# A merged attention and expert stage: bias on ScalarE, four PSUM banks for the last shared tiles, routing in five steps, and all expert weights split ahead of the routed stage

## The chip, the cores and the metric

The kernel runs on one core of a Trainium2 chip. The metric is the device time of one execution in microseconds (us), from launch to end. Three runs of the kernel before gave 1182.62, 1175.19 and 1180.13 us, with a median of 1180.13 us. The profiled execution is a fourth one.

## The reference

Four sequences of 1024 tokens, width 512, go through a cross-attention block and a mixture-of-experts block, each with a layer norm ahead and a residual sum behind. All is float32.

```python
def _L0_xcond_ref(query, key, value, tau, delta, Wq, bq, Wk, bk, Wv, bv, Wo, bo):
    q = _split_heads(query @ Wq.T + bq)          # 16 heads of 32; keys and values: 64 rows per sequence
    k = _split_heads(key @ Wk.T + bk)
    v = _split_heads(value @ Wv.T + bv)
    scores = jnp.einsum('bhqd,bhkd->bhqk', q, k)
    scores = scores * tau[:, :, None, None] + delta[:, None, None, :]
    scores = scores / jnp.sqrt(jnp.asarray(DK, scores.dtype))
    p_attn = jax.nn.softmax(scores, axis=-1)
    ...
    return x @ Wo.T + bo

def _L0_ffn_ref(x, gate_w, up_w, up_b, down_w, down_b, sh_up_w, sh_up_b, sh_down_w, sh_down_b):
    shared = jax.nn.silu(x @ sh_up_w + sh_up_b) @ sh_down_w + sh_down_b
    scores = jax.nn.softmax(xf @ gate_w.T, axis=-1)
    topk_w, topk_i = jax.lax.top_k(scores, 2)     # 8 experts, 2 per token, weights made to sum to 1
    ...
    h = jax.nn.silu(jnp.einsum('nd,edh->neh', xf, up_w) + up_b)
    ye = jnp.einsum('neh,ehd->ned', h, down_w) + down_b
    y = jnp.einsum('ned,ne->nd', ye, comb).reshape(b, s, d)
    return y + shared

x = x + _L0_xcond_ref(_layernorm(x), ctx_1024, ctx_1024, ...)
x = x + _L0_ffn_ref(_layernorm(x), ...)
```

## The kernel before

The 4096 tokens are 32 tiles of 128 tokens. Almost every float32 operand of TensorE (PE) is split into a float16 high part and a float16 low part, and a product is made of three float16 products (high by high, high by low, low by high). A block of 512 x 512 weights is thus 12 matmuls per tile. Three stretches follow each other.

**The prologue** loads x, the context and the attention weights, splits the weights and makes the keys and values.

**The merged stage** is one loop `for T in range(STEPS)` of 43 steps, written out once for each engine; every engine runs its instructions in the order in which they stand, and semaphores hold them together. In step T, tile T is in the middle of the attention (transposes of the probabilities, L1201 and L1207; probabilities by values, L1238; the output parts are divided and split by VectorE, DVE, L1023 to L1034), tile T-1 gets its output projection, its residual sum (L1014) and the second layer norm (L1040, `nhi` on ScalarE, ACT, L564, `nlo` on GpSimd, POOL, L703), tile T-2 its gate logits, and the scores of tile T+2, the queries (L502) and the first layer norm of tile T+9 (L748, L489, L609) are prepared. Ten steps behind (LAG = 10), tile s = T-10 goes through the shared expert: `up_shared` (four column groups, each a bias matmul of 3 rows, L1177, and 12 matmuls, L1182), a tanh on ACT (L579), three DVE operations (L1043, L1046, L1048) that end in `hidden_split`, the down product, and the sum with the residual (L1004, `y_done`). All of it uses one PSUM bank, `ffn_ps`. SyncE (SP) stores tile s-1 (`store_y`, L425), then loads tile s+1 (`load_shared`: a DMA transpose, L417, and the residual rows, L421).

Steps 10 to 34 also route, in five groups of 8, 8, 8, 4 and 4 tiles: shift logits, pick first, pick second, then weigh and place, all on DVE, with the steps in the tables `PICKED_AT` to `PLACED_AT`. `DISPATCH_AT` says in which step POOL dispatches a tile: it loads the tile's rows (L673), copies the routing data in (L681) and scatters the rows twice into `sorted_rows` (L685). `load_row(d+1)` waits until the scatters of tile d-1 have landed. Sixteen more scatters of padding rows (L723) end POOL's work.

The nine weight places (0 is the shared expert, 1 to 8 the routed ones) have eight chunks of 128 x 512 each. A chunk is loaded by SP (L406), its high part made by ACT (L574), its low part by DVE (L1057, counted by `wst_split`). One chunk per step goes in steps 0 to 15, two per step in steps 34 to 41, and the other 40 in the routed stage.

**The routed stage** has 39 slots of 256 rows. For each, PE makes 48 up and 24 down matmuls (L371), ACT the silu (L1329), DVE the split and the weighted sum (L1375, L1377, L1389), and POOL an adding scatter to the output (L1359). PE waits with `weights_there` until the slot's weights are split. The routed stage starts when every engine has left the merged stage.

## Time and profile before

| what | value |
|---|---|
| median of three runs | 1180.13 us |
| profiled execution | 1171.96 us, its span 1170.2 us |
| PE busy | 1024.7 us (88%) |
| DVE busy | 669.0 us (57%) |
| POOL busy | 519.4 us (44%) |
| ACT busy | 463.5 us (40%) |
| chunk loads, DMA | 72 of 256 KB |

The span is the time from the first to the last instruction; the profiled execution has 1.8 us around it. "Busy" counts instructions that run; an engine that waits isn't busy. In each row of a timeline the first number is the start and the second the duration, both in us from the span's start; a number in brackets at the end is how long the engine had been idle, with the instruction or DMA that ended the wait.

### The profile page before, as it was taken

The numbers are of one execution on the slowest core, as the hardware profiler recorded it, in microseconds if no ns is written. First come the engines' busy times: TensorE is split into PE (matmuls) and PEld (weight loads), VectorE is DVE, ScalarE is ACT, GpSimd is POOL, SyncE is SP. The second block draws the span as 40 slices with busy tenths as digits, with TensorE's granted clock in tenths as the row PEclk, the third lists the DMA queues.
The fourth block names the chain that finished last, engine by engine and source line by source line (L and its number), as shares of the span: only waits on it lengthen the run. The fifth ranks groups of instructions, "written<-read, shape, count | busy, mean of one in ns | idle before, by whom it ended". The sixth has DMA issues, their size and how long they took to land. (4 is left out here: it accounts for less than half of the span.)

```text
span 1170.2 us, 23449 instructions
## 1 busy us (share of the span) xinstructions
PE 1024.7 (88%) x8450; PEld 664.2 (57%) x8450; DVE 669.0 (57%) x1146; ACT 463.5 (40%) x705; POOL 519.4 (44%) x522
## 2 busy tenths in 40 slices
PE   3986888999899998999986566699999999999995
PEld 2443555665566665666553234466666666666663
DVE  6748786888776777556855533244444443333332
ACT  2454575655445544444421111233343342322221
POOL 4245575644466665655564445033223322333223
PEclk9988998999899999999998799799999999999998
DMA  9001322443445454445558678398998987666654
GB/s 330 13 10 64 109 97 85 127 111 125 125 139 164 150 142 126 149 129 154 147 191 261 204 240 268 84 154 148 141 163 144 142 158 126 96 107 106 104 93 54
DMA packets 184040, 160.31 MB, mean 137 GB/s; under 512 B 133494, under 2 KB 134009, under 8 KB 183804
## 3 DMA queue, kind: packets, MB, share of 16 engines
q1 hardware_dynamic: 161904, 106.65, 36.0%
q0 software_dynamic: 20192, 50.80, 20.0%
q8 instruction: 74, 1.21, 0.4%
q10 hardware_dynamic: 1836, 1.36, 0.4%
q14 instruction: 34, 0.28, 0.1%
HBM read 61.30 MB, written 68.64 MB: 111 GB/s over the span
## 5 line engine op out<-in xcount | busy, mean ns | idle before, releaser
L371 PE MATMUL psum<-arena 128*128 128x256 f16 (+2 forms) x3960 | 690.0, 334 | 62.9 <-DVE arena L1048 35.3
L371 PEld LDWEIGHTS psum<-arena 128*128 128x128 f16 (+1 forms) x3960 | 386.1, 99 | 331.0 <-issue 49.5
L1359 POOL DMA_INDIRECT out<-arena x78 | 125.6, 1611 | 313.6 <-DVE arena L1389 305.7
L1375 DVE CAST arena<-arena 128x512 f16<-128x512 f32 x78 | 33.3, 427 | 157.1 <-ACT arena L1329 157.1
L1340 ACT ACTIVATE arena<-arena 128x512 f32 x78 | 56.2, 722 | 147.7 <-DVE arena L1389 147.6
L1389 DVE SCALAR_TENSOR_TENSOR arena<-psum,arena 128x512 f32<-128x512 f32 x78 | 58.6, 751 | 96.0 <-PE psum L371 88.8
L1182 PE MATMUL psum<-arena 128*128 128x128 f16 x1536 | 112.8, 225 | 0.0
L1329 ACT ACTIVATE arena<-psum,small 128x256 f32<-128x256 f32 x156 | 65.6, 471 | 111.6 <-PE psum L371 111.6
L1182 PEld LDWEIGHTS psum<-arena 128*128 128x128 f16 x1536 | 90.2, 100 | 9.1
L621 POOL TENSOR_TENSOR arena<-arena 128x1024 f16<-128x1024 f32 x32 | 67.9, 2123 | 26.6 <-ACT arena L508 26.6
L615 POOL TENSOR_SCALAR small<-small 128x1 f32<-128x1 f32 x55 | 18.9, 344 | 135.6 <-DVE small L1019 102.0
L360 PE MATMUL psum<-small,arena 128*128 128x128 f16 x768 | 60.3, 223 | 20.0 <-POOL arena L609 19.7
L1095 PE MATMUL psum<-arena 128*128 128x256 f32 x256 | 71.6, 402 | 5.6 <-ACT arena L502 5.3
L685 POOL DMA_INDIRECT sorted_rows<-arena x64 | 64.8, 1012 | 18.8 <-issue 9.7
L360 PEld LDWEIGHTS psum<-small,arena 128*128 128x128 f16 x768 | 50.5, 100 | 38.1 <-issue 23.0
L1043 DVE SCALAR_TENSOR_TENSOR psum<-arena,psum 128x512 f32<-128x512 f32 x32 | 22.3, 697 | 73.9 <-ACT arena L579 73.9
L609 POOL TENSOR_TENSOR arena<-arena 128x512 f16<-128x512 f32 x32 | 38.4, 1203 | 46.5 <-ACT arena L489 46.5
L564 ACT ACTIVATE arena<-arena 128x512 f16<-128x512 f32 x32 | 20.1, 630 | 96.2 <-DVE arena L1040 96.2
L547 ACT ACTIVATE arena<-psum 128x1024 f16<-128x1024 f16 x32 | 32.7, 1021 | 62.8 <-PE psum L1201 62.8
L1177 PE MATMUL psum<-small,arena 3*128 3x128 bf16 x128 | 29.1, 227 | 30.5 <-DVE arena L1004 30.5
L1377 DVE TENSOR_TENSOR arena<-arena 128x512 f16<-128x512 f32 x78 | 54.0, 692 | 2.7
L754 DVE TENSOR_REDUCE small<-psum 128x16 f32<-128x1024 f32 x32 | 39.0, 1218 | 25.8 <-PE psum L1098 25.7
(174 smaller groups left out, 1288.1 us busy)
## 6 DMA issues: line engine op xcount, KB each, us to landing
arena<-in_ffn_w SPq DMA_DIRECT2D x72, 256.0 KB, 4.2
xrows<-arena SPq DMA_DIRECT2D x32, 512.0 KB, 2.9
arena<-in_x SPq DMA_DIRECT2D x56, 256.0 KB, 4.0
arena<-xrows SPq DMA_DIRECT2D x32, 256.0 KB, 4.4
out<-arena SPq DMA_DIRECT2D x32, 256.0 KB, 2.5
arena<-xrows POOLq DMA_DIRECT2D x32, 256.0 KB, 3.7
arena<-in_down_b SPq DMA_DIRECT2D x1, 2304.0 KB, 12.1
arena<-in_x SPq DMA_DIRECT2D x2, 1024.0 KB, 8.4
```

The costliest lines, as they stand in the source:

```text
L360: last = eng.transpose(d[:, h, k, :], src_hi_lo[:, h, k * P:(k + 1) * P], ident)
L371: last = eng.matmul(dst, lhs(a, k), rhs(c, k), start=(n == 0), stop=(n == 3 * KB - 1))
L621: pool.tensor_tensor(phl[:, i % 2, LO, :], prob[:, i % 2, :], phl[:, i % 2, HI, :], ALU.subtract).then_inc(plo_done, 1)
L685: pool.indirect_dma_start(out=sorted_rows[:, :], out_offset=bass.IndirectOffsetOnAxis(ap=row[:, D + META + k:D + META + k + 1].bitcast(U32 ...
L754: dve.tensor_reduce(rowmax[:, i % 2, :], s3, AX.X, ALU.max).then_inc(max_done, 1)
L1095: pe.matmul(bank[:, j * 256:(j + 1) * 256], qT[:, qi, g, col:col + P], kblk[:, b, g, :], start=(j == 0), stop=False, skip_group_check=True)
L1182: last = pe.matmul(ffn_ps[:, cols], weights[:, 0, 0, a, k, cols], eT[:, s % NET, c, k, :], start=False, stop=(n == 3 * KB))
L1329: ins = act.activation(shid[:, m, :], sup_ps[n % 2][:, a, i, :], ACT.Silu, bias=upb[:, bass.ds(place * KB + m, 1)], scale=1.0 / WSCALE)
L1340: act.activation(wbias[:, u, :], downb[:, bass.ds(place, 1), :].rearrange("p o n -> p (o n)"), ACT.Copy, scale=slot_meta[:, n % NMETA, u, ...
L1359: pool.indirect_dma_start(out=out[:, :], out_offset=bass.IndirectOffsetOnAxis(ap=slot_meta[:, n % NMETA, u, 0:1].bitcast(U32), axis=0), in ...
L1377: dve.tensor_tensor(lo, hid_a, hi, ALU.subtract).then_inc(shid_split, 1)
L1389: dve.scalar_tensor_tensor(out=sout[:, n % 2, u, :], in0=sdown_ps[u], scalar=slot_meta[:, n % NMETA, u, bass.ds(E + place, 1)], in1=wbias[ ...
```

## The change

1. **Bias of the shared expert.** The 128 bias matmuls and the splitting of the bias row (DVE, step 1) go. ACT adds the bias with four activations of 128 x 128 in PSUM ahead of the tanh. The rest of step 1's preparation moves to steps 2 to 4.
2. **Four banks for the last tiles.** From s = DRAIN = 23 (step 33) on, the shared tiles rotate over four banks, the down product of tile s-1 stands behind the up product of tile s, and DVE's sum of tile s-1 behind the split of tile s. `hhl` has two buffers.
3. **Routing in finer pieces.** Weigh and place are a step apart for the first groups; dispatch begins a step later; slots and pads are placed in steps 36 and 37.
4. **All weights split in the merged stage.** Two chunks per step in steps 0 to 35. The even chunk is split by ACT and DVE, the odd one by ACT (two activations) and POOL. Places 0 and 8 are split into their home; the other seven go through a small buffer to HBM (`store_chunk` on SP) and are fetched, 2 MB each, by ACT's DMA queue at the end of steps 28, 31, 34 and 38. The routed stage has no chunk work and no `weights_there`.
5. **Order of the early steps.** In steps 0 to 9 the transposed attention output has a PSUM bank of its own (bank 7), and ACT turns x and makes q earlier.

```diff
+SHIFTED_AT = {10: 0, 18: 1, 26: 2, 30: 3, 33: 4}
+FIRST_AT = {11: 0, 19: 1, 27: 2, 31: 3, 34: 4}
+SECOND_AT = {12: 0, 20: 1, 28: 2, 32: 3, 34: 4}
+WEIGHED_AT = {13: 0, 21: 1, 29: 2, 33: 3, 35: 4}
+PLACED_AT = {14: 0, 22: 1, 30: 2, 33: 3, 35: 4}
+DISPATCH_AT = {**{15 + i: (i,) for i in range(16)}, 31: (16, 17), 32: (18, 19, 20), 33: (21, 22, 23),
+               34: (24, 25, 26, 27), 36: (28, 29, 30, 31)}
+PLACE_ORDER = (0, 8, 1, 2, 3, 4, 5, 6, 7)
+RESIDENT = 2
+CHUNKS_AT = {i: (2 * i, 2 * i + 1) for i in range(PLACES * CHUNKS // 2)}
+FETCHED_AT = {28: (1, 2), 31: (3,), 34: (4, 5, 6), 38: (7,)}
+DRAIN = TILES + 1 - LAG
+FFN_BANKS = (6, 0, 1, 7)
...
                 def load_chunk(c):
                     if c >= 2:
-                        sp.wait_ge(wst_split, c - 1)
+                        wait_split(sp, c - 2)
...
+                def store_chunk(c):
+                    if c // CHUNKS >= RESIDENT:
+                        wait_split(sp, c)
+                        place, half, k = chunk_home(c)
+                        sp.dma_start(split_places[place].rearrange("p (m h k n) -> p m h k n", m=2, h=2, k=KB)
+                                     [:, half, :, k, :], wsplit[:, c % 2, :, :]).then_inc(split_stored[c % 2], 16)
...
                     if tile_of(T - 1):
                         sp.wait_ge(xrow_ready, T)
                         sp.dma_start(xrows[T - 1], xrow[:, (T - 1) % 2, :]).then_inc(xrow_stored[(T - 1) % 2], 16)
+                    for c in CHUNKS_AT.get(T, ()):
+                        store_chunk(c)
+                    for c in CHUNKS_AT.get(T + 1, ()):
+                        load_chunk(c)
```

On ACT, in step T:

```diff
+                    if T < LAG:
+                        x_turned(T + TB, turn_b_ps)
+                    for c in CHUNKS_AT.get(T, ()):
...
+                        act.wait_ge(wstage_loaded[c % 2], 16 * (c // 2 + 1))
+                        hi, _ = chunk_parts(c)
+                        last = act.activation(hi, wstage[:, c % 2, :], ACT.Copy, scale=WSCALE)
+                        if c % 2:
+                            last = act.activation(wstage[:, c % 2, :], wstage[:, c % 2, :], ACT.Copy, scale=WSCALE)
+                        last.then_inc(wst_hi, 1)
+                    if T < LAG and T % 4 != 3:
+                        q_out(T + KB + 1)
                     if tile_of(T - 1):
                         act.wait_ge(ln2_done, T)
...
                     if tile_of(s):
+                        bank = psum[:, ffn_bank(s), :]
                         act.wait_ge(up_done, s + 1)
-                        act.wait_ge(down_done, s)
-                        act.activation(tanh_f, ffn_ps, ACT.Tanh, scale=0.5 / WSCALE).then_inc(tanh_done, 1)
+                        for m in range(KB):
+                            cols = slice(m * P, (m + 1) * P)
+                            last = act.activation(bank[:, cols], bank[:, cols], ACT.Identity, bias=upb16[:, m:m + 1])
+                        last.then_inc(biased, 1)
+                        act.wait_ge(biased, s + 1)
+                        act.wait_ge(gated, s)
+                        act.activation(tanh_f, bank, ACT.Tanh, scale=0.5 / WSCALE).then_inc(tanh_done, 1)
...
+                    if T in FETCHED_AT:
+                        act.wait_ge(q_mm, TILES)
...
+                        for place in FETCHED_AT[T]:
...
+                            act.dma_start(weights[:, place].rearrange("p m h k n -> p (m h k n)"), split_places[place]
+                                          ).then_inc(place_fetched[place], 16)
+                for place in PLACE_ORDER[RESIDENT:]:
+                    act.wait_ge(place_fetched[place], 16)
```

On POOL, in step T, ahead of `load_row` and the dispatches:

```diff
+                    for c in CHUNKS_AT.get(T, ()):
+                        if c % 2:
+                            pool.wait_ge(wst_hi, c + 1)
+                            hi, lo = chunk_parts(c)
+                            pool.tensor_tensor(lo, wstage[:, c % 2, :], hi, ALU.subtract).then_inc(pool_split, 1)
```

On DVE:

```diff
+                def add_shared(s):
+                    dve.wait_ge(down_done, s + 1)
+                    dve.wait_ge(yrow_loaded[s % NROW], 16 * (s // NROW + 1))
...
+                    if tile_of(s - 1) and s <= DRAIN:
+                        add_shared(s - 1)
...
                     if tile_of(s):
                         dve.wait_ge(tanh_done, s + 1)
...
+                    if tile_of(s - 1) and s > DRAIN:
+                        add_shared(s - 1)
...
                     for c in CHUNKS_AT.get(T, ()):
-                        dve.wait_ge(wst_hi, c + 1)
...
+                        if c % 2 == 0:
+                            dve.wait_ge(wst_hi, c + 1)
...
                 def place_slots():
+                    wait_split(dve, PLACES * CHUNKS - 1)
```

On PE:

```diff
+                    if s < DRAIN:
+                        pe.wait_ge(oT_ready if s == 0 else y_done, LAG if s == 0 else s)
+                    elif s < DRAIN + 4:
+                        pe.wait_ge(x1_done, TILES)
+                        pe.wait_ge(sub_done, TILES)
+                        pe.wait_ge(y_done, DRAIN)
+                    else:
+                        pe.wait_ge(y_done, s - 3)
...
-                        pe.matmul(ffn_ps[:, cols], upb3[:, cols], ones3, start=True, stop=False)
...
+                    if tile_of(s) and s < DRAIN:
+                        down_shared(s)
+                    elif tile_of(s - 1) and s > DRAIN:
+                        down_shared(s - 1)
```

In the routed stage, `up` on PE loses this line:

```diff
-                    weights_there(n)
```

`wait_split(eng, c)` waits for `dve_split` where c is even and for `pool_split` where it is odd. `hi, lo` are the chunk's home in `weights` for places 0 and 8, and the two halves of `wsplit[:, c % 2]` for the others.

Three places show how the instructions move. The first is DVE in the last steps. In the kernel before, the sum of tile s-1 (L1004) comes first, then the three operations that make the hidden parts of tile s, then two chunks (L1057).

```order
L1057 SCALAR_TENSOR_TENSOR arena<-arena 128x512 x2
L1004 SCALAR_TENSOR_TENSOR arena<-psum,arena 128x512
L1043 SCALAR_TENSOR_TENSOR psum<-arena,psum 128x512
L1046 TENSOR_SCALAR arena<-psum 128x512
L1048 SCALAR_TENSOR_TENSOR arena<-psum,arena 128x512
```

In the change (here in step 34) the sum is L1080, the three operations are L1127 to L1134, and L1146 is the even chunk.

```order
L1127 SCALAR_TENSOR_TENSOR psum<-arena,psum 128x512
L1132 TENSOR_SCALAR arena<-psum 128x512
L1134 SCALAR_TENSOR_TENSOR arena<-psum,arena 128x512
L1080 SCALAR_TENSOR_TENSOR arena<-psum,arena 128x512
L1146 SCALAR_TENSOR_TENSOR arena<-arena 128x512
```

The sum, which `store_y` on SP waits for, has moved behind the three operations on the next tile.

The second is SP from step 34 on. In the kernel before a step has `store_y` (L425), `load_shared` (L417, L421) and two chunk loads (L406).

```order
L425 DMA out<-arena 128x512
L417 DMA_TRANSPOSE arena<-xrows 128x8x128
L421 DMA arena<-xrows 128x512
L406 DMA arena<-in_ffn_w 128x512 x2
L425 DMA out<-arena 128x512
```

In the change steps 34, 35 and the start of 36 have `store_y` (L461), `load_shared` (L453, L457), the stores of two split chunks (L443) and, in step 34, two chunk loads (L435).

```order
L461 DMA out<-arena 128x512
L453 DMA_TRANSPOSE arena<-xrows 128x8x128
L457 DMA arena<-xrows 128x512
L443 DMA split_places<-arena 128x2x512 x2
L435 DMA arena<-in_ffn_w 128x512 x2
L461 DMA out<-arena 128x512
L453 DMA_TRANSPOSE arena<-xrows 128x8x128
L457 DMA arena<-xrows 128x512
L443 DMA split_places<-arena 128x2x512 x2
L461 DMA out<-arena 128x512
L453 DMA_TRANSPOSE arena<-xrows 128x8x128
```

Between `load_shared` of one step and `store_y` of the next there is now an instruction that waits for a split on POOL.

The third is POOL from the fourth dispatch of step 34 to the first of step 36: L748, L756 and L760 are a dispatch, L793 is the subtract of the odd chunk.

```order
L748 DMA arena<-xrows 128x512
L756 COPY arena<-arena 128x26
L760 DMA sorted_rows<-arena 35072x536 x2
L793 TENSOR_TENSOR arena<-arena 128x512
L748 DMA arena<-xrows 128x512
L756 COPY arena<-arena 128x26
```

The subtract of the last chunk, which SP's last store of a chunk waits for, stands behind the dispatches of step 34. In the kernel before POOL has nothing but dispatches and pads from step 33 on.

## Rows read from the trace of the kernel before

**Rows 1.** Windows: us, PE, PEld, DVE, ACT, POOL busy, PE clock, DMA share, GB/s.

```profile
150.35:162.74 12.39, 11.27 (x111) 7.08 (x110) 10.65 (x15) 8.92 (x13) 8.87 (x9) 1.00 0.30 106
424.64:442.16 17.52, 17.52 (x178) 11.43 (x176) 14.51 (x33) 7.73 (x11) 11.45 (x14) 1.00 0.47 150
```

**Rows 2.** The chain that ended last: start, us, what.

```profile
742.36 39.57 PE psum L371 x264
...
965.17 187.75 PE psum L371 x1296
```

**Rows 3.** PE timeline: the attention products of steps 0, 10 and 23.

```profile
74.80 1.50 PE L1238 MATMUL psum<-arena 128*128 128x66 f16 x24 [2.60 <-ACT arena L550]
...
222.15 0.90 PE L1238 MATMUL psum<-arena 128*128 128x66 f16 x24
...
465.42 0.90 PE L1238 MATMUL psum<-arena 128*128 128x66 f16 x24
```

**Rows 4.** PE timeline: query products of steps 2 and 7.

```profile
109.60 4.65 PE L371 MATMUL psum<-arena 128*128 128x512 f16 x12 [6.39 <-DVE arena L1014]
...
186.25 5.28 PE L371 MATMUL psum<-arena 128*128 128x512 f16 x12 [3.00 <-ACT arena L496]
```

**Rows 5.** ACT timeline of one early step, from `nhi` to the queries.

```profile
157.51 0.63 ACT L564 ACTIVATE arena<-arena 128x512 f16<-128x512 f32 x1 [2.39 <-DVE arena L1040]
...
158.57 1.00 ACT L496 ACTIVATE arena<-psum 128x1024 f16<-128x1024 f16 x1
159.47 0.68 ACT L502 ACTIVATE arena<-psum,small 128x512 f32<-128x512 f32 x1
```

**Rows 6.** DVE timeline: the chunk of that step, and that of step 10.

```profile
158.69 1.23 DVE L1057 SCALAR_TENSOR_TENSOR arena<-arena 128x512 f16<-128x512 f32 x1 [0.40 <-ACT arena L574]
...
231.46 0.66 DVE L1057 SCALAR_TENSOR_TENSOR arena<-arena 128x512 f16<-128x512 f32 x1
```

**Rows 7.** POOL timeline of that step: low part of x.

```profile
158.22 1.16 POOL L703 TENSOR_TENSOR arena<-arena 128x512 f16<-128x512 f32 x1 [1.03 <-ACT arena L564]
```

**Rows 8.** PE timeline: tile 26 and the start of tile 27.

```profile
671.63 0.21 PE L1177 MATMUL psum<-small,arena 3*128 3x128 bf16 x1 [0.88 <-DVE arena L1004]
671.78 0.84 PE L1182 MATMUL psum<-arena 128*128 128x128 f16 x12
...
678.29 2.76 PE L371 MATMUL psum<-arena 128*128 128x512 f16 x12 [2.87 <-DVE arena L1048]
681.93 0.21 PE L1177 MATMUL psum<-small,arena 3*128 3x128 bf16 x1 [0.87 <-DVE arena L1004]
```

**Rows 9.** POOL timeline: row loads of the dispatches of steps 31 to 35, last pad.

```profile
605.62 0.66 POOL L673 DMA_DIRECT2D arena<-xrows  x1
...
646.92 0.59 POOL L673 DMA_DIRECT2D arena<-xrows  x1 [7.61 <-DMA sorted_rows<-arena]
...
652.66 0.58 POOL L673 DMA_DIRECT2D arena<-xrows  x1 [2.39 <-DMA sorted_rows<-arena]
...
688.38 0.58 POOL L673 DMA_DIRECT2D arena<-xrows  x1 [4.47 <-DMA sorted_rows<-arena]
...
722.43 0.97 POOL L723 DMA_INDIRECT sorted_rows<-arena,small  x1 [0.30 <-issue]
```

**Rows 10.** SP timeline, step 37: `store_y`, then the transpose for the next tile.

```profile
681.81 0.34 SPq L425 DMA_DIRECT2D out<-arena  x1
682.25 1.29 SPq L417 DMA_TRANSPOSE arena<-xrows  x1
...
737.95 1.96 SPq L1308 DMA_TRANSPOSE arena<-sorted_rows  x1
```

**Rows 11.** DMA issues of the window 600:740, median us to landing.

```profile
arena<-in_ffn_w SPq DMA_DIRECT2D x16, 256.0 KB, 3.5
arena<-in_down_b SPq DMA_DIRECT2D x1, 2304.0 KB, 12.1
arena<-xrows SPq DMA_TRANSPOSE x9, 5.5
```

302 lines of the change are left out of this document (151 added, 151 removed).

## The prediction

> **What bounds the kernel now.** I read the chain of waits first, since it tells what ended last: from 742.36 us on it is TensorE (PE) almost without a break [rows 2]. The routed stage is thus bound by its matmuls: its last 1296 take 187.75 us, 18 slots of 72 at 10.43 us each. The start of that stage is bound by the end of the merged stage; SP's first load of the routed stage is issued at 737.95 [rows 10]. So I read the merged stage by windows and timelines, engine by engine.
>
> Steps 0 to 9 take 222.15 - 74.80 = 147.4 us [rows 3]. A regular one takes 12.39 us, with PE busy for 11.27 and DVE for 10.65 [rows 1]; the irregular ones hold long waits of PE, each followed by a slow product: in step 2 a wait of 6.39 us for DVE (which is splitting the bias row) and 4.65 us for twelve matmuls that take 2.76 elsewhere, in steps 3 and 7 a wait of 3.00 us for ACT and up to 5.28 us [rows 4, 8]. Steps 10 to 22 take 243.3 us [rows 3]; a regular one is 17.52 us with PE busy throughout [rows 1].
>
> In the last steps only the shared expert is left on PE, 10.30 us a tile, with 2.87 us of waiting for the hidden parts and 0.87 for the sum [rows 8]. Beside it POOL dispatches: from 605.62 to 688.38 twelve tiles, then four more and sixteen pads, to 723.4 [rows 9]. A dispatch takes 5.7 us undisturbed (646.92 to 652.66, 2.39 of it waiting for scatters); where the 2304 KB of `down_b` are in flight its wait is 7.61 [rows 9, 11]. So PE's tail ends last (about 736.5), and POOL's is only ten us behind it. A reader should see here that PE's tail has a second chain right below it.
>
> **Early steps (0 to 9).** Gone: the bias row's split (the 6.39 us wait and 1.9 of slow matmuls) and the two waits for turned x, 3.0 + 1.7 and 3.0 + 2.5. Added: ACT now does, ahead of `nhi`, the turn of x (0.9 us by the spacing of starts), three chunk activations (0.53 each, since `nhi` and one chunk take the 1.06 us from 157.51 to 158.57) and the queries (0.57), 3.0 us in all, where it had been idle 2.39 us [rows 5]. On `nhi` hang POOL's low part, the first norm on DVE, the row maximum and the next exponentials, so the step grows by 0.6 to 13.0 us [rows 5]. The bank of its own takes PE's last wait away, but this ring through ACT hides it. From step 8 on chunks are also stored, and SP's next loads stand behind the store, which waits for POOL's subtract at the step's end. By 4.3 us from the first norm to that subtract's end, 1.5 us of SP issue, and a landing of 3.5 us [rows 11] plus about 1 for the stores ahead (my estimate), the odd chunk is there 10.3 us after the first norm, where ACT wants it at 8.1: steps 8 and 9 take 2.1 us more. Sum: 10 x 13.0 + 4.2 + 1.5 for the moved preparation = 135.7, a gain of 11.7 us.
>
> **Steps 10 to 31.** PE loses four bias matmuls of 0.15 us a tile (671.63 to 671.78) [rows 8], so 16.9 us a step. But ACT gets four bias activations between `up` and the tanh. No row shows them; by the 0.68 us of a 128 x 512 activation out of PSUM [rows 5] they are between 0.7 (cost by size) and 2.7 (cost by count). I take 1.2. The ring over the late chunk (10.3), its activations (1.0), `nhi` (0.55), bias and tanh (1.7), hidden parts (2.15), statistics, chunk and back to the first norm (2.1) is 17.8 us, above PE's 16.9. Routing in five pieces leaves some 10 us of overhang on DVE in two groups. 13 x 17.8 + 10 = 241.4 against 243.3: 2 us gained up to step 22. In steps 23 to 31 there is no first norm and no such ring; PE's 5.4 us go against one more chunk and the placing on DVE, and I take nothing. With the first part the merged stage comes some **13 us earlier** to its tail. Bounds: nothing (each ring 0.6 us longer), or 25 (the chunk ring not closed).
>
> One rule speaks against the added POOL subtracts. The trace has a chunk's DVE operation at 1.23 us beside a POOL subtract of 1.16 and at 0.66 us alone [rows 6, 7]. The Trainium skill ("SBUF — State Buffer", section "Who interferes with whom") says that a DVE instruction with two SBUF inputs contends with a GpSimd instruction that reads SBUF, and that the loser blocks; by that rule, the trace agrees. The sum keeps the even chunk at about 1.1 us for this and nothing for the rest; 36 new subtracts that each cost DVE 0.57 would be 20 us, the third case below.
>
> **The tail (steps 32 to 42).** What it wants to gain: with rotating banks PE needs 3.1 + 2.8 = 5.9 us a tile in place of 10.3, up to 40 us over nine tiles. I cost this gain at nothing, for two waits that the order shows. *First*, `store_y(s-1)` stands on SP ahead of `load_shared(s+1)` and waits for the sum of tile s-1, which DVE now does behind the hidden parts of tile s. So the next tile's transpose starts only when this tile's hidden parts are done: up 3.1, bias, tanh and split 2.87 + 1.2, sum 0.7, SP 0.44, transpose landing 5.5 [rows 8, 10, 11] = **13.8 us a tile**, more than before, and more still if PE, idle for over 6 us of each, runs slow as it did behind the waits of the early steps (5.28 us in place of 2.76 [rows 4]). *Second*, SP stores chunks in steps 32 to 35 and waits for POOL's subtracts, which stand behind the dispatches of the step before: the last one (chunk 71) behind tile 27's dispatch. SP's queue, and so the shared tiles 27 to 31, wait for POOL.
>
> POOL goes from 605.6 through twelve dispatches to that point as it did to 688.4 before [rows 9]; in flight beside them are now places 3 to 6 (8 MB), against fewer shared tiles. I take 694, between 680 (5.7 us each and other work) and 718 (8 MB at the price of `down_b`, some 8 us per 2.3 MB). Then tile 27's transpose lands by 701.5, four periods of 14 bring tile 31 to 757.5, and up, hidden parts, down, sum and store (3.1 + 4.1 + 2.8 + 0.7 + 2.5) to 771, against 736.5: **34 us later**, before the 13 are taken off. POOL itself (four dispatches, sixteen pads at 1.28, landing) is done by 744, and place 7, asked for in step 38, lands under PE's tail.
>
> **Routed stage.** 39 slots take 410.6 us (742.36 to 1152.92); at 10.43 each they would take 406.8 [rows 2]: **4 us** for the waits and register loads that go. The chunk work removed on ACT, DVE and DMA was under PE and gives nothing; nothing covers less than before.
>
> **Sum** against the profiled execution: 1171.96 - 13 + 34 - 4 = 1189. That execution lies 8.2 us below the median of the runs shown; on the median it is 1180.13 + 17 = **1197 us**.
>
> **The rivals.**
> - *SP's and POOL's hold matters little* (0.22): POOL comes early to chunk 71 or the transposes land quickly enough. Then the end of POOL's own queue decides, 744 - 13 = 731 against 736.5, and with the routed stage 1180 - 5.5 - 4 = 1171 us; with POOL at its lower bound (680) 1157. For it: PE's idle time in the tail is real, and DMA has room in it. Against: both waits stand in the order, and the first alone gives 13.8 us a tile. It decides if the transposes' wait is off the ring.
> - *The attention steps get longer* (0.15): POOL's subtract and DVE's two-input operations block one another, or ACT's bias costs near 2.7 us. At 1 us in each of 20 steps, 1217 us. For it: DVE has 14.5 us of work in a step of 17.5 already; against: DVE has slack where it waits for the tanh.
> - *The parts cancel* (0.13): the gain of the early steps is larger (steps 2, 3 and 7 all at 12.4), and the tail ends 15 us late, around 1184.
> - *The forecast* (0.50): a tail held by SP and POOL, 1183 to 1215 by the bounds of POOL's 680 to 718 and of a period of 13 to 16 us.
>
> About 1% (12 us) is what a measurement can tell from no change. The range runs from 1160 to 1222. Faster by over 1% needs the first rival's lower half or more from the early steps, 0.16; within 1% the rest of it, the cancelling case and the forecast's lower edge, 0.26; slower 0.58.
>
> **What would show it.** Steps 0 to 9 near 136 us, with ACT waiting for a chunk's DMA from step 8 on; steps 10 to 22 near 17.8 us each and PE no longer full in them; in the tail, SP's chunk stores waiting on POOL, a transpose issued right behind each sum, and up products 13 to 16 us apart; the routed stage at 407 us. The forecast is wrong if the up products of tiles 27 to 31 stand under 10 us apart, or if SP's last chunk store isn't later than 670.

## The result, and the profile after

The changed kernel takes 1236.08 us (median of four runs, 1230.04 to 1240.07) against 1179.78 for the kernel before in the same comparison: a ratio of 1.048 (95% interval 1.042 to 1.053). The forecast was 1197, with a range that ended at 1222. It is slower, as forecast, but by 56 us in place of 17. The profiled execution has a span of 1234.7 us against 1170.2, so there are 64.5 us to be found (the profiled execution of the kernel before lies 8 us under its median, which is the difference to the 56). All medians and ratios here are over undisturbed executions; one of e4's four (1233.96 us) was disturbed and is left out. The four marks of [rows 3] and [rows 10], read in the profile after: the attention products of steps 0, 10, 23 and 31 on PE, then SP's first transpose of the routed stage.

```profile
75.09 1.12 PE L1344 MATMUL psum<-arena 128*128 128x66 f16 x17 [2.60 <-ACT arena L591]
...
205.52 0.91 PE L1344 MATMUL psum<-arena 128*128 128x66 f16 x24 [0.22 <-ACT arena L591]
...
469.43 0.75 PE L1344 MATMUL psum<-arena 128*128 128x66 f16 x19
...
611.57 0.90 PE L1344 MATMUL psum<-arena 128*128 128x66 f16 x24
...
809.19 1.98 SPq L1406 DMA_TRANSPOSE arena<-sorted_rows  x1
```

| stretch (us) | before | after | forecast | measured |
|---|---|---|---|---|
| steps 0 to 9 | 147.4 | 130.4 | -11.7 | -17.0 |
| steps 10 to 22 | 243.3 | 263.9 | -2 | +20.6 |
| steps 23 to 30 | 133.0 | 142.1 | 0 | +9.1 |
| tail: product of step 31 to the routed stage | 139.6 | 197.6 | +34 | +58.0 |
| routed stage to the end of the span | 432.2 | 425.5 | -4 | -6.7 |

The rest (0.3) lies ahead of step 0. So two terms failed: the attention steps from 10 on (+30 in place of -2), and the tail (+58 in place of +34).

**Steps 10 on.** Windows of the profile after, one for each of steps 10 to 14, and the sum over all thirteen (stretch, length, busy time and instructions of PE, PEld, DVE, ACT, POOL, then the granted clock of TensorE, the DMA share and GB/s):

```profile
205.50:226.60 21.10, 18.20 (x170) 11.41 (x171) 13.29 (x21) 13.00 (x22) 11.57 (x12) 0.92 0.50 158
226.60:243.30 16.70, 16.58 (x174) 11.01 (x172) 12.24 (x21) 10.53 (x18) 8.56 (x9) 1.00 0.44 138
243.30:265.40 22.10, 18.35 (x176) 12.78 (x174) 18.35 (x30) 11.74 (x19) 11.28 (x12) 0.92 0.45 140
265.40:282.90 17.50, 16.69 (x175) 11.07 (x173) 13.95 (x25) 11.72 (x19) 8.59 (x9) 1.00 0.52 156
282.90:306.20 23.30, 19.03 (x174) 13.37 (x172) 19.52 (x30) 11.85 (x19) 12.07 (x13) 0.85 0.46 138
...
sum 263.90, PE 233.73 PEld 156.97 DVE 199.74 ACT 153.72 POOL 152.89; mean PE 17.98 PEld 12.07 DVE 15.36 ACT 11.82 POOL 11.76
```

The same sum for the kernel before:

```profile
sum 243.30, PE 231.69 PEld 151.21 DVE 187.30 ACT 122.43 POOL 139.82; mean PE 17.82 PEld 11.63 DVE 14.41 ACT 9.42 POOL 10.76
```

A reader sees two kinds of step. The short ones (16.7 and 17.5) are as forecast. Long ones, of 19.7 to 24.2, are eight of the thirteen (steps 10, 12, 14, 15, 16, 18, 20, 22); in the kernel before only two of the thirteen were above 19 us (24.9 and 23.3). In the long steps PE waits, in step 14 for DVE's sum of the shared tile (L1080) and in step 18 for ACT:

```profile
288.05 5.07 PE L1278 MATMUL psum<-arena 128*128 128x128 f16 x48 [4.22 <-DVE arena L1080]
...
378.45 2.08 PE L1184 MATMUL psum<-arena 128*128 128x256 f32 x4 [4.57 <-ACT arena L543]
```

Over steps 10 to 22 PE waits 19.5 us in seven waits for L1080 and 7.5 in two for L543; in the kernel before it waits 11.4 us in four for the same sum (L1004) and not for ACT. TensorE has two clock levels, 1.2 and 2.4 GHz, and the mean granted clock of the long steps falls to 0.92 or 0.85 of the higher one. In step 14 it is 0.67 up to 292.00 and 1.00 from 296.00 on, and the 48 up products behind the wait take 5.07 us where they take 2.84 without one (step 31). So a part of the wait is paid a second time. Behind the wait of 0.81 us in step 13 the clock stays at 1.00. On DVE, step 14 reads:

```profile
291.69 1.10 DVE L1123 TENSOR_SCALAR arena<-arena,small 128x512 f32<-128x512 f32 x1
295.12 0.69 DVE L1127 SCALAR_TENSOR_TENSOR psum<-arena,psum 128x512 f32<-128x512 f32 x1 [2.33 <-ACT arena L636]
...
301.86 1.06 DVE L1020 TENSOR_TENSOR arena<-arena 128x64 f32<-128x64 f32 x1
302.95 1.08 DVE L1021 TENSOR_TENSOR arena<-arena 128x64 f32<-128x64 f32 x1
304.07 1.99 DVE L1022 TENSOR_TENSOR arena<-arena 128x8 f32<-128x8 f32 x1
```

DVE waits 2.33 us for the tanh (L636); in step 13 of the kernel before it was 1.70. The last three, part of `place_pairs`, take 0.23, 0.23 and 0.17 us there; here POOL works beside them. Two other small operations of that step of the kernel before were slow already, though (L921 with 1.16 us and L923 with 1.84). Over steps 10 to 22 the routing operations of 128 x 8 and 128 x 64 are busy for 25.9 us before and 32.8 after; 10 of them take over 0.5 us before, 19 after. Grouped over steps 10 to 22 (busy, mean ns, then the idle time ahead and what ended it), first the residual sum and the gating operation of the kernel before, then the same two and the bias of after:

```profile
L1014 DVE SCALAR_TENSOR_TENSOR arena<-psum,arena 128x512 f32<-128x512 f32 x13 | 8.9, 688 | 16.1 <-PE psum L371 16.1
L1043 DVE SCALAR_TENSOR_TENSOR psum<-arena,psum 128x512 f32<-128x512 f32 x13 | 9.1, 697 | 18.5 <-ACT arena L579 18.5
```

```profile
L1097 DVE SCALAR_TENSOR_TENSOR arena<-psum,arena 128x512 f32<-128x512 f32 x13 | 8.9, 684 | 7.5 <-PE psum L399 4.7 <-POOL arena L769 2.8
L1127 DVE SCALAR_TENSOR_TENSOR psum<-arena,psum 128x512 f32<-128x512 f32 x13 | 9.1, 696 | 35.4 <-ACT arena L636 35.4
L632 ACT ACTIVATE psum<-psum,small 128x128 f32<-128x128 f32 x52 | 14.3, 339 | 0.0
```

DVE waits 17 us more for the tanh and 11 us less for PE's projection, while PE waits more for DVE: the ring of PE, ACT and DVE has grown longer than PE's own work. A tile's four bias activations take 1.10 us together (339 ns each, overlapping), close to the 1.2 that the forecast took.

**The tail.** POOL's row loads and chunk subtracts (its last one, L793, is chunk 71), to be read against [rows 9]:

```profile
660.61 0.59 POOL L748 DMA_DIRECT2D arena<-xrows  x1 [1.16 <-DMA sorted_rows<-arena]
679.28 0.58 POOL L748 DMA_DIRECT2D arena<-xrows  x1 [15.30 <-DMA sorted_rows<-arena]
691.53 0.58 POOL L748 DMA_DIRECT2D arena<-xrows  x1 [8.90 <-DMA sorted_rows<-arena]
...
721.39 1.16 POOL L793 TENSOR_TENSOR arena<-arena 128x512 f16<-128x512 f32 x1
```

SP's chunk stores (L443), and the store and transpose of a shared tile (L461, L453):

```profile
677.87 18.61 SPq L443 DMA_DIRECT2D split_places<-arena  x2
...
708.25 14.71 SPq L443 DMA_DIRECT2D split_places<-arena  x2
723.00 0.47 SPq L461 DMA_DIRECT2D out<-arena  x1
723.58 1.30 SPq L453 DMA_TRANSPOSE arena<-xrows  x1
738.15 0.34 SPq L461 DMA_DIRECT2D out<-arena  x1
738.59 1.31 SPq L453 DMA_TRANSPOSE arena<-xrows  x1
```

And PE's up products of tiles 27 to 31:

```profile
728.46 5.04 PE L1278 MATMUL psum<-arena 128*128 128x128 f16 x48 [9.48 <-DMA arena<-xrows]
743.53 4.37 PE L1278 MATMUL psum<-arena 128*128 128x128 f16 x48 [7.44 <-DMA arena<-xrows]
765.55 5.26 PE L1278 MATMUL psum<-arena 128*128 128x128 f16 x48 [15.06 <-DMA arena<-xrows]
779.66 5.04 PE L1278 MATMUL psum<-arena 128*128 128x128 f16 x48 [6.26 <-DMA arena<-xrows]
793.17 5.11 PE L1278 MATMUL psum<-arena 128*128 128x128 f16 x48 [5.88 <-DMA arena<-xrows]
```

Both holds of the forecast stand there: SP's stores wait 18.6 and 14.7 us for POOL, a transpose goes out 0.1 us behind the end of each store's issue, and the up products come 15.1, 22.0, 14.1 and 13.5 us apart. The 22.0 lies beside the fetch of place 7, asked for at 749.52.

### The profile page after: what moved, and what is told of

Read it like the earlier page. It is cut to its first block and busy times, and to the rows that moved or that the text cites. A ratio compares the mean times of both kernels' runs of the same rounds, so it can differ in the third digit from the quotient of the medians.

```text
span 1234.7 us, 23414 instructions
## 1 busy us (share of the span) xinstructions
PE 1015.4 (82%) x8322; PEld 673.4 (55%) x8322; DVE 644.5 (52%) x1098; ACT 515.5 (42%) x869; POOL 554.2 (45%) x558
## 3 DMA queue, kind: packets, MB, share of 16 engines
q0 software_dynamic: 20192, 50.80, 19.7%
## 5 line engine op out<-in xcount | busy, mean ns | idle before, releaser
L1450 POOL DMA_INDIRECT out<-arena x78 | 121.7, 1561 | 342.2 <-DVE arena L1480 341.8
L1278 PE MATMUL psum<-arena 128*128 128x128 f16 x1536 | 115.9, 249 | 96.5 <-DMA arena<-xrows 75.5
L1278 PEld LDWEIGHTS psum<-arena 128*128 128x128 f16 x1536 | 110.8, 114 | 100.5 <-DMA arena<-xrows 78.7
L1127 DVE SCALAR_TENSOR_TENSOR psum<-arena,psum 128x512 f32<-128x512 f32 x32 | 22.3, 696 | 174.1 <-ACT arena L636 174.1
L1184 PE MATMUL psum<-arena 128*128 128x256 f32 x256 | 74.6, 415 | 11.7 <-ACT arena L543 11.6
L760 POOL DMA_INDIRECT sorted_rows<-arena x64 | 65.1, 1017 | 18.8 <-issue 9.7
L632 ACT ACTIVATE psum<-psum,small 128x128 f32<-128x128 f32 x128 | 35.3, 338 | 87.3 <-PE psum L1278 87.3
L613 ACT ACTIVATE arena<-arena 128x512 f16<-128x512 f32 x72 | 42.8, 627 | 61.8 <-DMA arena<-in_ffn_w 61.7
L778 POOL TENSOR_TENSOR arena<-arena 128x512 f16<-128x512 f32 x32 | 38.5, 1202 | 49.1 <-ACT arena L621 49.1
L1184 PEld LDWEIGHTS psum<-arena 128*128 128x128 f32 x256 | 44.8, 195 | 24.4 <-ACT arena L543 11.1
L686 POOL TENSOR_TENSOR arena<-arena 128x512 f16<-128x512 f32 x32 | 37.7, 1179 | 41.5 <-ACT arena L530 41.5
## 6 DMA issues: line engine op xcount, KB each, us to landing
arena<-split_places ACTq DMA_DIRECT2D x7, 2048.0 KB, 11.7
```

What stands on the lines that cost most here:

```text
L613: last = act.activation(hi, wstage[:, c % 2, :], ACT.Copy, scale=WSCALE)
L760: pool.indirect_dma_start(out=sorted_rows[:, :], out_offset=bass.IndirectOffsetOnAxis(ap=row[:, D + META + k:D + META + k + 1].bitcast(U32 ...
L1184: pe.matmul(bank[:, j * 256:(j + 1) * 256], qT[:, qi, g, col:col + P], kblk[:, b, g, :], start=(j == 0), stop=False, skip_group_check=True)
L1278: last = pe.matmul(bank[:, cols], weights[:, 0, 0, a, k, cols], eT[:, s % NET, c, k, :], start=(n == 1), stop=(n == 3 * KB))
L1450: pool.indirect_dma_start(out=out[:, :], out_offset=bass.IndirectOffsetOnAxis(ap=slot_meta[:, n % NMETA, u, 0:1].bitcast(U32), axis=0), in ...
```

## Experiments on the tail

All ratios are to the kernel before, run beside them. "Tail" is the stretch of the table above in the profiled execution, as are all times of single stretches; the steps 10 to 22, which none of e1 to e4, c1, d1 and d2 touches, take 263.5 to 267.5 us in their traces and in after's, so a difference of under 4 us between two such stretches says little.

**e1: the first hold alone.**

```diff
-                    if tile_of(s - 1):
+                    if tile_of(s - 1) and s <= DRAIN:
                         store_y(s - 1)
                     if tile_of(s + 1):
                         load_shared(s + 1)
+                    if tile_of(s - 1) and s > DRAIN:
+                        store_y(s - 1)
```

> In the last steps (s > 23) SP issues the transpose of shared tile s+1 ahead of the store of tile s-1; nothing else is changed. Theory A (the forecast's first wait): the period of 13.5 to 15 us of the up products of tiles 28 to 31 is the ring over that store, so they come 6 to 9 us apart, the tail ends 20 to 35 us sooner and the whole takes 1201 to 1216. Theory B (the transposes are late because the 2 MB fetches are in flight, and PE is slow): the periods stay above 12 us and the whole stays within 8 us of the changed kernel's 1236.

**e2: the second hold alone.**

```diff
+DVE_ODD = 32
...
-                        if c % 2:
+                        if c % 2 and T < DVE_ODD:
...
-                        if c % 2 == 0:
+                        if c % 2 == 0 or T >= DVE_ODD:
```

The first condition is that of ACT's second activation and of POOL's subtract, the second that of DVE's split.

> From step 32 on DVE splits the odd chunks too (ACT's second activation and POOL's subtract go), so that SP's chunk stores no longer wait for POOL's dispatches; the order on SP is that of the changed kernel. Theory A (the forecast's second wait): SP's three long waits for POOL (6.7, 18.6 and 14.7 us) go, the last chunk is split by about 685 in place of 721, and with the same periods of 14 us the whole takes 1200 to 1212. Theory B (the stores then wait for their own DMA or the fetches, and POOL's dispatches stay as late): the gain is under 8 us, 1228 to 1236.

**e3: both.**

> Both edits: transpose ahead of the store, and the late odd chunks on DVE. Theory A: neither SP nor POOL holds PE's tail any longer, which then ends by about 740; POOL's own queue (last padding scatter at 763 in the changed kernel, some 3 us to land) ends the merged stage, 40 us sooner than now: about 1196, under the 1202 of the better single edit by less than the sum of both. Theory B (PE's slow tail and the fetches bound it): 1215 or more.

| run | median us | ratio (95%) | tail | POOL's last pad ends | routed stage starts |
|---|---|---|---|---|---|
| e1 | 1213.4 | 1.033 (1.030, 1.035) | 174.4 | 776.9 | 789.7 |
| e2 | 1217.1 | 1.037 (1.031, 1.043) | 181.3 | 770.5 | 793.8 |
| e3 | 1218.0 | 1.037 (1.034, 1.039) | 191.6 | 792.7 | 805.1 |

e1 gives 23 us by the medians and 18 by the ratios, inside its forecast; its up products come closer together, with one exception. e2 gives 19 us by the medians and 13 by the ratios, between its two theories and short of the 1212 that theory A allowed; the last chunk is split at 698 in place of 722 (685 was expected). Both holds are real. Together they give no more than one: e3 missed theory A's 1196 by 22 us. The reason is in e3's trace: neither PE nor SP ends the stage any longer. In e2 the up products still come 12.5 to 20 us apart and SP's last store ends it; in e1 the last five stand 7.9, 12.3, 8.0 and 7.8 us apart, and POOL's last pad ends it. In e3 POOL's last pad ends it, 16 us later than in e1, and POOL's row loads read:

```profile
674.42 0.59 POOL L751 DMA_DIRECT2D arena<-xrows  x1 [13.38 <-DMA sorted_rows<-arena]
...
686.76 0.58 POOL L751 DMA_DIRECT2D arena<-xrows  x1 [9.00 <-DMA sorted_rows<-arena]
...
740.65 0.58 POOL L751 DMA_DIRECT2D arena<-xrows  x1 [24.68 <-DMA sorted_rows<-arena]
```

The first two lie beside the fetch of places 4 to 6 (asked for at 663.80), the third beside that of place 7 (715.21). Other transfers stand beside it too; PE in the same stretch:

```profile
737.38 4.98 PE L1282 MATMUL psum<-arena 128*128 128x128 f16 x48 [21.21 <-DMA arena<-xrows]
```

(e3's profiled execution is the slowest of its five, 1231.8 us against a median of 1218.0, so its tail is long for this kernel; the 24.68 may have its share in that.)

**e4: both, and the fetches later** (`FETCHED_AT`: places 4 and 5 in step 38, 6 in step 40, 7 in step 42).

> As the run with both edits, and the fetches of places 4 to 6 (2 MB each) move from step 34 to steps 38 and 40, that of place 7 to step 42. Theory A: POOL's two long waits for scatters (15.3 and 8.9 us) were the three fetches in flight beside them; they fall to 2 to 5 us, POOL's last scatter comes 15 us sooner, and the whole takes about 1183, unless the last fetch (12 us or more after its issue) ends the stage, which then gives back 5 to 10 of it. Theory B: the waits have another cause (the pad and row traffic itself); they stay, and the late fetches make it 5 to 10 us slower than the run with both edits.

Measured 1216.4 us, ratio 1.036 (1.033, 1.038): no gain. The 13.4 and 9.0 of e3 became 10.0 and 7.8, and instead the waits at the later fetches grew to 8.3, 7.7 and 10.9. Theory A fell, in two ways. A fetch that is moved still costs POOL's queue: POOL's waits for scatters at the row loads of tiles 16 to 31 add up to 80.8 us here and to 67.5 in c1 below, which fetches nothing in this stretch. And most of the two long waits was never the fetches': c1 still has 9.7 and 7.8, beside the 2304 KB of `down_b` (asked for at 655.53).

**c1: the fetches of places 4 to 7 out of the merged stage.**

```diff
-FETCHED_AT = {28: (1, 2), 31: (3,), 34: (4, 5, 6), 38: (7,)}
+FETCHED_AT = {28: (1, 2), 31: (3,)}
+LATE_FETCH = {14: 4, 19: 5, 24: 6, 27: 7}
...
+                    if n in LATE_FETCH:
+                        pe.wait_ge(place_fetched[LATE_FETCH[n]], 16)
```

`LATE_FETCH` gives a place to each slot that needs one first. ACT issues all four fetches as the routed stage starts, and PE waits ahead of the up product of the slot.

> As the run with both edits of the tail (transpose ahead of the store, late odd chunks on DVE), and the fetches of places 4 to 7 (2 MB each) leave the merged stage: ACT issues them at the start of the routed stage, and PE waits for each ahead of the slot in which this input first needs it (14, 19, 24 and 27). Theory A (in the tail everything waits for a full DMA: POOL waited 13.4, 9.0, 5.6, 5.3, 4.5 and 24.7 us for scatters in the run with both edits, against 2.4 us undisturbed): about 45 us of these waits go, POOL's last scatter comes at 742 to 752 in place of 793, the routed stage starts 12.5 us behind it, at 755 to 765, and the whole takes 1170 to 1183; the routed stage itself is not longer by more than 2 us. Theory B (POOL's waits are its own scatters' and the split stores' cost): POOL's last scatter stays past 775 and the whole above 1200.

Measured 1225.1 us, ratio 1.038 (1.036, 1.040): a miss in the whole. Its tail is 167.4 and POOL's last pad ends at 766.7 in place of e3's 792.7, so a part of theory A holds; the routed stage gives it back at its start. SP's first transpose and PE's first product of that stage, and a window:

```profile
779.04 19.19 SPq L1411 DMA_TRANSPOSE arena<-sorted_rows  x1
...
802.56 77.74 PE L401 MATMUL psum<-arena 128*128 128x256 f16 x536 [72.86 <-DMA arena<-sorted_rows]
```

```profile
779.00:800.00 21.00, 0.00 (x0) 0.00 (x0) 0.00 (x0) 0.00 (x0) 0.00 (x0) 0.50 1.00 405
```

Nothing computes for 21 us while the DMA moves 405 GB/s. SP's transpose, which starts 1 us behind the first of four fetches of 2 MB, takes 19.19 us to be issued (19.27 in c2), and 2 us where none stands ahead of it [rows 10]. The stretch from this transpose to the end is 445.4 us against after's 425.5.

**d1: the same fetches one by one, behind ACT's work for slots 2, 4, 6 and 8.**

> As the run with the fetches of places 4 to 7 in the routed stage, but ACT issues them one by one after its work for slots 2, 4, 6 and 8, in place of all at the stage's start. Theory A (a DMA transpose issued behind 8 MB of fetches stands until they have landed: SP's first transpose took 19.2 us in place of 2): the first product comes 4.2 us behind the first transpose as in the kernel before, the whole falls by 18 to 21 us to 1204 to 1208, and later slots lose at most 2 us. Theory B (the routed stage slows by the fetches' mere traffic): the 20 us spread over later slots and the whole stays above 1218.

Measured 1207.8 us, ratio 1.025 (1.021, 1.028), 17 us under c1: theory A for the whole. Its first product stands 4.3 us behind the first transpose again. But the fetches aren't free: from the first transpose to the end d2, d3 and d4 (below), which fetch in the same way, take 434.0, 431.4 and 434.1 us against after's 425.5, more than the 2 us that the theory allowed (439.1 in d1's own trace, whose execution is the slowest of its five). In d2 PE waits 5.80 us for sorted rows at 861, a wait that after's trace doesn't have. So the late fetches give back about what the routed stage had gained. With d1's tail still at 166.9 against 139.6, 27 us were left.

**d2: d1, and a ring of four row buffers for POOL's dispatches from tile 16 on** (rows loaded two tiles ahead).

```diff
-                        pool.wait_ge(scattered[d % 2], 32 * (d // 2))
+                        pool.wait_ge(tail_scattered[d % 4], 32 * ((d - 16) // 4))    # d >= 20
```

> As the run before it, and POOL dispatches tiles 16 to 31 from a ring of four row buffers (two in the space of the queries, which are dead by then) and loads rows two tiles ahead. Theory A (with SP's order and the fetches mended, POOL's queue is what is left of the tail's loss: from step 31 on sixteen dispatches, each with a wait of 2.4 to 9.7 us for scatters, its last scatter at 767, and 12.5 us from there to the routed stage): the last scatter comes 20 to 30 us sooner, the tail falls from 167 to 140 to 147 us and the whole to 1180 to 1188. Theory B (PE's chain over transposes and chunks is as late as POOL, or the DMA is full): under 10 us of gain.

Measured 1173.8 us, ratio 0.997 (0.994, 1.000), 34 us under d1 and level with the kernel before; the tail is 127.1 us, shorter than before the change. More than expected: POOL's waits for scatters at the sixteen row loads fall from 67.5 us to 17.6, its last pad ends at 724.4 in place of 769.6, and the up products from 684 on come 6 to 10 us apart. What was left of the tail's loss was POOL's queue.

## Experiments on the attention steps

**a1: the four bias activations left out.**

> The changed kernel without ScalarE's four bias activations (the shared expert's bias is left out; the tanh follows the up product directly). Theory A (the bias stands on the ring of the attention steps, up product, ACT, hidden parts on DVE, and DVE has no slack left): DVE's wait for the tanh falls from 2.5 to about 1.4 us a step, the stretch of steps 10 to 22 from 263.9 to about 250 us, steps 23 to 30 lose another 5 to 9, and the whole takes 1210 to 1222. Theory B (the steps are held by the POOL subtracts' contention with DVE and by the chunk's DMA, the forecast's own ring): the stretch stays above 259 us and the whole above 1228.

**a2: POOL's subtract on 8 of 512 columns.**

> The changed kernel, where from step 10 on POOL's subtract for the odd chunk covers only 8 of its 512 columns (the rest of these low parts is left out). Theory A (POOL's subtract blocks DVE's two-input operations, and POOL's own queue comes later): DVE's small routing operations, 1.1 to 2.0 us beside POOL now, fall towards the 0.23 us that they take alone, and the stretch of steps 10 to 22 falls from 263.9 to 250 to 257 us. Theory B (the added work on ACT is what counts, POOL's other operations block DVE as before): the stretch stays within 3 us of 263.9.

**r1: weigh and place in one step** (`PLACED_AT` 13, 21 and 29 in place of 14, 22 and 30).

> The changed kernel with only its routing table altered: for the first three groups weigh and place stand in one step again (13, 21 and 29), as in the kernel before. Theory A (what the attention steps lost is the DVE ring in every step, and the routing's spread over five steps matters little): steps 10 to 22 take 261 to 267 us, the whole stays within 5 us of 1236. Theory B (each step with a piece of routing pays an overhang of its own, so fewer pieces cost less): steps 14 and 22 fall to about 18 us without steps 13 and 21 rising as much, and the stretch takes 255 to 259 us.

| run | median us | ratio (95%) | steps 10 to 22 | steps 23 to 30 |
|---|---|---|---|---|
| after | 1236.1 | 1.048 (1.042, 1.053) | 263.9 | 142.1 |
| a1 | 1208.6 | 1.027 (1.023, 1.032) | 248.3 | 137.2 |
| a2 | 1227.7 | 1.043 (1.038, 1.047) | 261.3 | 141.2 |
| r1 | 1243.9 | 1.055 (1.052, 1.057) | 270.0 | 144.6 |

a1: the bias is 15.6 + 4.9 = 20.5 of the 29.7 us that these steps lost (27 us of the whole). DVE's wait for the tanh falls to 19.6 us, near the 18.5 of the kernel before:

```profile
L1122 DVE SCALAR_TENSOR_TENSOR psum<-arena,psum 128x512 f32<-128x512 f32 x13 | 9.1, 696 | 19.6 <-ACT arena L631 19.6
```

a2: the subtract is 3.5 us of these steps (6 to 8 of the whole), not 20, and the 3.5 are within the differences between alike traces. Of the three slow operations of step 14 two stay at 1.06 and 1.89 us, so there POOL's other operations block them, which the kernel before has too. In all, though, 12 small routing operations take over 0.5 us in a2 in place of 19, and their busy time falls from 32.8 to 27.3 us: the added subtracts do slow DVE, but little of that reaches the length of the steps. r1 came out slower than both its theories: weigh and place in one step made the stretch 6 us longer (steps 14 and 22 take 26.8 and 27.4), 2.5 us beyond the longest of the alike traces. In two executions that points to a small gain of the split, and doesn't prove it.

**d3: d2 without the bias; c2: c1 without it; d4: d2 with the bias on PE again, everything computed** (the bias row's split spread over steps 1 and 5 to 8).

> As the run before it, and without the four bias activations on ScalarE (the shared expert's bias is left out). With every cost found so far taken away it shows whether the account closes. Theory A: the two effects add, 20 us less than the run before it: 1150 to 1163, at or under the kernel before (1176). Theory B (the attention steps' gain is lost again, since POOL's queue depends on the last routing step and not on PE): under 10 us of it is left, 1160 to 1175.

> As the run before it, without ScalarE's four bias activations (the shared expert's bias is left out). Theory A (the account closes: bias 20 us, tail mended): 1160 to 1168, within 1.5% of the best kernel built on the old one (1150.6), from which it then differs by the chunk work in the attention steps. Theory B (an unnamed cost is left): 1175 or more.

> The changed kernel with the four findings mended and nothing left out: SP issues the transpose ahead of the store, DVE splits the late odd chunks, places 4 to 7 are fetched in the routed stage behind slots 2 to 8, POOL has a ring of four row buffers; and the shared expert's bias is added by PE again (four matmuls a tile, the bias row's split on DVE spread over steps 1 to 8) in place of ScalarE's four activations. Theory A (the bias cost 20 us because it lengthens the ring ACT to DVE; PE has room for its 0.6 us a tile while DVE holds the step): steps 10 to 22 take 245 to 252 us, steps 23 to 30 137 to 141, and the whole 1150 to 1160, 1.5 to 2.5% under the kernel before. Theory B (PE is as full as DVE, so the bias costs there what it cost on ACT): steps 10 to 22 above 258 and the whole 1168 or more.

| run | median us | ratio (95%) | steps 0 to 9 | 10 to 22 | 23 to 30 | tail |
|---|---|---|---|---|---|---|
| c2 | 1198.2 | 1.016 (1.012, 1.019) | 130.0 | 247.7 | 137.1 | 161.0 |
| d3 | 1149.3 | 0.977 (0.973, 0.982) | 129.1 | 245.6 | 138.6 | 125.9 |
| d4 | 1163.8 | 0.989 (0.985, 0.994) | 137.1 | 245.5 | 141.4 | 131.9 |

The bias adds up with the other edits: 27 us from c1 to c2 (c2's own number missed by what c1 had missed), 24.5 from d2 to d3. d3, the changed kernel with its tail mended and its bias left out, is 2.3% under the kernel before; it beats its expectation of 1160 by 11 us, which nothing here explains. d4 is a half miss: the stretch of steps 10 to 22 is as theory A has it, and at 245.5 us no longer than without any bias (d3), but the bias row's split costs 8 us of the early steps, and the last columns are a few us longer.

## Experiments on the kernel before

**b1: the early steps' order alone** (output transposed into bank 7, ACT's turn and queries ahead of `nhi`, bias row split over steps 5 to 8). **b2: b1 and the four banks, transpose ahead of the store, chunks as before. b4: b1 and the ring of four row buffers. b3: all of them.**

> The kernel before with only the early-step part of the change: the transposed attention output in bank 7 in steps 0 to 9, ACT turning x and making the queries ahead of the high part of the norm, and the bias row's split spread over steps 5 to 8. Theory A: the 17 us that the changed kernel gains up to the product of step 10 come from this part, and none of it is lost later: the stretch of steps 0 to 9 falls from 147.4 to about 130 us and the whole to 1158 (ratio 0.985). Theory B (an early gain runs into POOL's dispatch queue, which ends 10 us before PE's tail): the stretch gains 17 us but the whole only 8 to 12.

> As the run before, with the four rotating banks for the last shared tiles too, the transpose of tile s+1 issued ahead of the store of tile s-1, and the chunks as in the kernel before (one a step up to step 15, two from step 34, the rest in the routed stage). Theory A (the banks are worth what PE idles in the tail once no chunk store, fetch or store order holds it, and POOL's queue ends next): the tail gets 5 to 13 us shorter than in the run with the early steps alone, where POOL's padding scatters end it: 1146 to 1153. Theory B (the shared tiles wait for their transposes' landing or for chunk loads instead): under 3 us.

> The kernel before with the early-step part and the ring of four row buffers, but one bank for the shared tiles as in the kernel before. Theory A (in the old tail PE's chain and POOL's queue with its 12.5 us end within a few us of each other, so that mending one alone gives nothing: the banks alone gave nothing, 1165 against 1162): the routed stage starts within 3 us of 728.6 and the whole takes 1158 to 1164; only both together give the 12 us. Theory B (POOL's queue alone was the bound and the banks are worth nothing in any tail): 1150 to 1154, as with both.

> As the kernel before with the early steps and the four banks, and POOL dispatches tiles 16 to 31 from a ring of four row buffers (two in space of the dead first norm) and loads rows two tiles ahead, so that a dispatch no longer waits for the scatters of the tile before last. Theory A (in that run POOL's queue, with its last scatter at 714.4 and some 12.5 us from it to the routed stage, hides what the banks gain): POOL is done by 695, PE's tail ends the stage at about 717, the routed stage starts at 718 to 721 in place of 727 and the whole takes 1152 to 1159. Theory B (more scatters at once only delay the shared tiles' transposes and chunk loads): the routed stage starts at 727 or later, 1163 or more.

| run | median us | ratio (95%) | steps 0 to 9 | tail | POOL's last pad ends | routed stage starts |
|---|---|---|---|---|---|---|
| b1 | 1162.3 | 0.987 (0.983, 0.990) | 132.9 | 141.0 | 708.2 | 728.7 |
| b2 | 1165.2 | 0.990 (0.987, 0.993) | 132.9 | 141.4 | 714.4 | 727.0 |
| b4 | 1159.4 | 0.985 (0.981, 0.989) | 134.3 | 137.6 | 679.6 | 724.5 |
| b3 | 1150.6 | 0.977 (0.972, 0.981) | 134.4 | 129.5 | 685.8 | 716.7 |

b1: the early steps' 14.5 us arrive in full (its theory A had 17). What b2 adds to b1 gains nothing (1146 to 1153 was expected), what b4 adds at most 3 us, both together 12: the old tail has two chains, and one must shorten both. b2's end shows the second one. Its last pad on POOL, SP's last stores, windows of the stretch behind them, and the routed stage's first transpose:

```profile
713.47 0.97 POOL L746 DMA_INDIRECT sorted_rows<-arena,small  x1 [0.31 <-issue]
```

```profile
708.60 4.98 SPq L441 DMA_DIRECT2D out<-arena  x2
```

```profile
714.50:717.00 2.50, 0.00 (x0) 0.00 (x0) 0.00 (x0) 0.00 (x0) 0.00 (x0) 0.63 0.54 206
717.00:726.90 9.90, 0.00 (x0) 0.00 (x0) 0.00 (x0) 0.00 (x0) 0.00 (x0) 0.50 0.00 0
```

```profile
727.02 1.86 SPq L1370 DMA_TRANSPOSE arena<-sorted_rows  x1
```

From 717 to 727 no engine computes and no DMA moves a byte. b3 is the fastest of all runs that compute everything: 2.3% under the kernel before (1.9 to 2.8 by its interval), 7% under the changed one.

## Why the prediction was right or wrong

**Early steps: right in kind, 5 us too small, and partly by luck.** The ten steps take 13.04 us on the mean, as the forecast's 13.0 for ACT's ring. But the plain ones (1, 2, 7 and 8) take 12.0 to 12.6, so the ring was priced too high, and steps 3 to 6 take 13.1 to 14.2. Of the late chunk's 2.1 us in each of steps 8 and 9 only step 9 shows its part: it takes 14.9 us, with ACT waiting 2.10 us for the chunk's DMA. b1 has 14.5 of the 17.0 us from this part alone.

**Steps 10 to 22: the failed step is "routing in five pieces leaves some 10 us of overhang".** The bias at 1.2 was right. The ring of 17.8 us in every step wasn't quite: the five short steps take 16.7 to 17.6 us, and in step 11 PE is busy for 16.58 of 16.70 us. The miss is what comes on top. At the short steps' mean of 17.2 us thirteen steps would be 224 us, so the eight long ones add some 40 us (an estimate from the step lengths) where the forecast had 10. The long ones are 10, 12, 14, 18, 20 and 22, and behind them 15 and 16, which have no routing at all; the routing of steps 11, 13, 19 and 21 doesn't show in their length. The forecast compared PE's 16.9 with one ring over the late chunk and asked no more: it didn't ask what PE waits for when DVE is late. The rows answer: DVE's sum of the shared tile, which stands behind the routing and the scores' operations of the step before; the lower clock behind the wait adds to its price.

What made the overhang so long is shown in part. DVE's busy time rose from 187.3 to 199.7 us over the stretch, but that alone isn't it: DVE is as busy in a1 (199.5) and in d4 (200.0), where the stretch takes 248.3 and 245.5 us. What both take away are ACT's four activations between the up product and the tanh, 1.10 us a tile, and with them go 15.6 us or more; d4, with the same bias on PE, doesn't pay for it in this stretch. So the bias is two thirds of the 29.7 us. Of the rest, some 9 us, a2 gives at most 3.5; the late chunk's DMA, for which ACT waits 12.9 us in steps 10 to 22, was not tried by itself, and this part of the cause stays open.

**Steps 23 to 30: "I take nothing" failed too.** They lost 9.1 us, 4.9 of them to the bias; steps 28 and 29 take 17.6 and 23.4 us in place of 14.7 and 14.6.

**The rule on shared ports.** The prediction priced it at 20 us and gave it to a rival (its "third case below" is the second of its list). By a2 the subtracts of steps 10 to 30 cost 3.5. The Trainium skill ("SBUF — State Buffer", section "Who interferes with whom") has a DVE instruction with two SBUF inputs contend with a GpSimd instruction that reads SBUF, and one of the two block for the whole instruction. This case's traces agree in kind: the rows of L1020 to L1022 above stand at 1.06 to 1.99 us in place of 0.17 to 0.23, and a2 has 12 such slow operations in place of 19. But the 5.5 us by which these operations get faster in a2 hardly shorten the steps, and the even chunk, which the sum had kept at about 1.1 us for this, takes 0.66 in all of steps 10 to 22.

**The rival "attention steps get longer"** was the case that came true, beside the forecast's tail and not in place of it. It stood at 0.15 and 1 us a step in 20 steps; measured 29.7 us over 21. Its 1217 was the forecast's 1197 with 20 us added, so it did hold the tail. What put 1236 outside the range is that both were larger than priced at once: the attention steps by 32 us against the forecast, the tail by 24.

**The tail: mechanism right, two of its numbers wrong.** The holds are shown by e1 and e2; the period of 13.8 us was measured at 13.5 to 15.1, with up products at 4.4 to 5.3 us where the sum had 3.1, so other terms were shorter. Chunk 71 was forecast at 694 less 13 and came at 721.4: 26 of the 40 us are the attention steps. The other 14 lie in POOL's queue with its waits of 15.3 and 8.9 us, beside `down_b` and 6 MB of fetches; by c1's 9.7 and 7.8 without these fetches some 7 us of the two waits are the fetches' (an estimate from the two traces). Place 7 was to land "under PE's tail"; beside it one period grew from 14 to 22 us. These 14 and 8 us are most of the 24 by which the tail missed its forecast. That a fetch also holds POOL the forecast had not seen: e3's 24.68.

**"POOL's tail is only ten us behind": wrong, it was level.** The prediction took POOL's last instruction and a short landing. In seven runs the routed stage starts 12.3 to 12.8 us behind POOL's last scatter (e1, e3, e4, b2, c1, c2, d1), against 3.0 behind SP's last store in others (among them after, e2, b1, b3). In the kernel before, 723.4 + 12.5 = 735.9 stands beside 733.6 + 3.0 = 736.6; the stage started at 737.95, and in d2 and d3, where the two ends are as close, it also starts later than both sums, by 0.7 and 2.2 us. So the rival "SP's and POOL's hold matters little" had next to no time to gain: with both holds mended (e3) POOL's queue is next, at once. Of the edits tried, taking the fetches out shortened that queue by 26 us (c1 against e3) and the ring of row buffers by 45 (d2 against d1), by these traces.

**Routed stage: right**, 6.7 us for the forecast's 4. It was bought with 14 MB written in the steps before and read again, 8 of them from step 34 on, where POOL, SP and PE all wait for DMA; c1, without these 8, has a tail of 167.4 us against e3's 191.6.

## What to carry to other kernels

Before you cost a gain in a stretch, list every chain that ends within some 15 us of it, each with what its engine still does behind its last instruction, and see that the change shortens them all. An operation of 1 us on an engine with time to spare costs its full length when it stands on the ring that sets the step (here 1.10 us of bias a tile, and 1.2 us a step back in a1). An engine's busy time doesn't tell this: DVE's was the same in the slow and in the quick version. Ask who waits for whom, and where the irregular pieces will then go. Mechanisms that lie in different stretches add (the bias was worth 27, 27 and 25 us beside three different tails); a range should hold the sum of their upper prices.
